# A graph network's edge counts: two counts per 16-bit cell, spans of 16 nodes

**Trace summary.** One profiled execution on the slowest core, in us unless ns is written; L12 is line 12 of the kernel. 1 busy time (PEld: TensorE's weight loads), 2 busy tenths in 40 slices (PEclk: granted clock), 3 DMA queues, 4 the chain that ended last, 5 costly groups with the idle time before them and its releaser, 6 DMA issues. The chain is left out here.

```text
span 3119.0 us, 51498 instructions
## 1 busy us (share of the span) xinstructions
PE 2204.7 (71%) x15623; PEld 1873.4 (60%) x15625; DVE 1507.0 (48%) x4417; ACT 1739.4 (56%) x1656; POOL 175.4 (6%) x101
## 2 busy tenths in 40 slices
PE   3832266566655655799999992799999950499971
PEld 1421144444433333699999992699999940499951
DVE  5975499998888777233333335233333255100001
ACT  0001114567878878566666651566666730399971
POOL 1584000000000000000000000000000010000000
PEclk9975599999988878799999996799999985799995
DMA  3321100011111111422222301422222211433302
GB/s 107 132 71 53 54 10 26 38 44 51 51 57 57 51 57 57 144 74 103 75 74 74 104 12 37 145 77 101 74 74 85 90 42 41 142 149 149 135 15 82
DMA packets 134249, 234.92 MB, mean 75 GB/s; under 512 B 24300, under 2 KB 109907, under 8 KB 127539
## 3 DMA queue, kind: packets, MB, share of 16 engines
q1 hardware_dynamic: 126420, 222.69, 20.4%
q0 software_dynamic: 7648, 9.87, 1.1%
HBM read 177.13 MB, written 55.26 MB: 75 GB/s over the span
## 5 line engine op out<-in xcount | busy, mean ns | idle before, releaser
L1250 PE MATMUL bank<-ring,parts 128*128 128x368 f32 x4998 | 905.8, 337 | 92.6 <-ACT ring L1177 75.9
L1250 PEld LDWEIGHTS bank<-ring,parts 128*128 128x128 f32 x4998 | 836.3, 190 | 121.3 <-issue 95.1
L1006 PE MATMUL bank<-hot_key,hot_low 128*128 128x392 bf16 x2352 | 528.1, 375 | 343.2 <-ACT bank L959 251.2
L1006 PEld LDWEIGHTS bank<-hot_key,hot_low 128*128 128x128 bf16 x2352 | 334.9, 148 | 536.6 <-issue 510.6
L1025 DVE TENSOR_SCALAR hot_key<-key_iota,key_steps 128x392 bf16<-128x392 bf16 x2352 | 569.2, 316 | 0.0
L1177 ACT ACTIVATE ring<-raw 128x2576 fp32r<-128x2576 uint8 x238 | 554.2, 2350 | 10.8 <-DMA raw<-counts 9.6
L957 ACT ACTIVATE staged<-bank 128x784 uint8<-128x784 f32 x391 | 321.6, 822 | 309.8 <-PE bank L1006 309.5
L1190 DVE TENSOR_TENSOR onehot<-node_iota,dst_steps 128x512 f32<-128x512 f32 x220 | 152.3, 692 | 613.9 <-PE bank L1272 613.9
L1272 PEld LDWEIGHTS bank<-onehot,edge_msg 128*128 128x128 f32 x3520 | 426.0, 193 | 8.8 <-ACT edge_msg L1166 8.8
L1272 PE MATMUL bank<-onehot,edge_msg 128*128 128x64 f32 x3520 | 420.3, 273 | 8.2 <-ACT edge_msg L1166 8.2
L1166 ACT ACTIVATE edge_msg<-bank 128x1024 f32<-128x1024 f32 x220 | 225.7, 1026 | 357.0 <-PE bank L1260 357.0
(11 more groups left out here) (206 smaller groups left out, 1110.1 us busy)
## 6 DMA issues: line engine op xcount, KB each, us to landing
raw<-counts SPq DMA_DIRECT2D x51, 2254.0 KB, 8.2
counts<-staged SPq DMA_DIRECT2D x97, 392.0 KB
attr_ring<-in_attr_tiles SPq DMA_DIRECT2D x880, 16.0 KB, 1.7
feat<-in_edge_attr SPq DMA_DIRECT2D x20, 625.0 KB
table<-nodes SPq DMA_DIRECT2D x3, 3125.0 KB
table_sb<-table SPq DMA_DIRECT2D x18, 448.0 KB, 6.5
nodes<-in_x SPq DMA_DIRECT2D x1, 3125.0 KB
x_rows<-in_x SPq DMA_DIRECT2D x1, 3125.0 KB
```

Source lines behind the costliest of these rows:

```text
L1006: last = nc.tensor.matmul(flat_banks[:, bass.ds(at, BLOCK)], hot_low[:, h, :, k], hot_key[:, h, k, :], start=False, stop=False, skip_group ...
L1250: last = nc.tensor.matmul(bank[g % 2][:, 0:GCOLS], parts[:, k * SPLIT + s, part, :], ring[:, n % CRING, s, :], start=(k == s == part == 0) ...
```

**Timings so far.**

| | before |
|---|---|
| median of 3 runs | 3117.32 us (3114.38 to 3124.91) |
| the profiled execution | 3120.74 us, span 3119.0 us |
| TensorE busy | 2204.7 us (71%), 15,623 matmuls |
| VectorE busy | 1507.0 us (48%) |
| ScalarE busy | 1739.4 us (56%) |
| mean granted TensorE clock | 0.881 of full speed |

**Computes.**

```python
def gcn_conv(x, src, dst, W, b, n_nodes):
    h = x @ W.T
    norm = dinv[src] * dinv[dst]
    out = segment_sum(h[src] * norm[:, None], dst, n_nodes)
    return out + b
...
e = relu(_bn(edge_attr @ ee_w1 + ee_b1)) @ ee_w2 + ee_b2
h = h + segment_sum(e, dst, N)
neigh = segment_sum(h[src], dst, N)
z = h + neigh          # then two dense layers with batch norm and relu
```

**Change tried.** Spans hold 16 destinations instead of 8. A cell now counts edges of two high parts, 25 apart: an edge of the first half adds 1 to it, an edge of the second half 256. The key one-hot is multiplied by that worth through a second scalar per partition, so a span has 25 x 16 = 400 columns and fills one bank. ScalarE evicts one span at a time as 16-bit integers. The dense passes read the two halves of a cell as its two bytes (bytes two apart), in eight pieces of 7 and 6 high parts instead of seven pieces of 7. The check that all edges were counted is done for each half, for which the sources are loaded and compared at the start.

```diff
-NARROW = 8
+NARROW = 16
-BLOCK = SRCS * NARROW
+PAIRS = -(-SRCS // 2)
+FIRST_HALF = PAIRS * P
+BLOCK = PAIRS * NARROW
-UNIT = 2
+UNIT = 1
-UNITRING = 4
+UNITRING = 8
-SLOT = NARROW * 64
+SLOT = BANK
-GWIN = 46
+GWIN = 23
+PIECES = ((0, 7), (7, 6), (13, 6), (19, 6), (25, 6), (31, 6), (37, 6), (43, 6))
+FIRST_PIECES = 4
...
-        counts = dram("counts", (P, NARROWS * BLOCK), U8)
+        counts = dram("counts", (P, NARROWS * BLOCK), U16)
...
+                sp.dma_start(src_all, A["src"].rearrange("(p c) -> p c", p=WINDOW)).then_inc(s_dst, 16)
...
+                link(dve, v.tensor_scalar(upper, src_all, float(FIRST_HALF), None, ALU.is_ge, ALU.add,
+                                          accum_out=col[0:WINDOW, 1:2]))
...
+                    link(dve, v.tensor_scalar(half, high, float(PAIRS), None, ALU.is_ge))
+                    link(dve, v.scalar_tensor_tensor(pair.bitcast(F32), half, -float(PAIRS), high, ALU.mult, ALU.add))
+                    link(dve, v.tensor_scalar(worth_out, half, 255.0, 1.0, ALU.mult, ALU.add))
...
+                        last = nc.scalar.activation(worth_steps[:, steps], bank[n % 2][:, SUPER:SUPER + P], ACT.Copy)
...
-        staged = sb("staged", [P, 2, STAGE, UNIT, BLOCK], U8, tail)
+        staged = sb("staged", [P, 2, STAGE, UNIT, BLOCK], U16, tail)
...
                                 last = v.tensor_scalar(hot_key[:, h, k, :], key_iota[:],
-                                                       key_steps[:, bass.ds(i * (2 * BATCH) + (h * BATCH + k), 1)], None,
-                                                       ALU.is_equal)
+                                                       key_steps[:, bass.ds(i * (2 * BATCH) + (h * BATCH + k), 1)],
+                                                       worth_steps[:, bass.ds(i * (2 * BATCH) + (h * BATCH + k), 1)],
+                                                       ALU.is_equal, ALU.mult)
...
-            raw = sb(f"raw_{layer}", [P, 2, GWIN * BLOCK], U8, tail)
+            raw = sb(f"raw_{layer}", [P, 2, GWIN * BLOCK], U16, tail)
...
-                src = raw[:, g % 2].rearrange("p (u s n) -> p s u n", u=GWIN, s=SRCS)[:, pieces[k]]
-                return ring[:, n % CRING].rearrange("p s (u n) -> p s u n", u=GWIN), src
+                at, size = PIECES[k]
+                half = k // FIRST_PIECES
+                src = raw[:, g % 2].bitcast(U8).rearrange("p (u s n c) -> p c s u n", u=GWIN, s=PAIRS, c=2)[
+                    :, half, at - half * PAIRS:at - half * PAIRS + size]
+                return ring[:, n % CRING, 0:size].rearrange("p s (u n) -> p s u n", u=GWIN), src
...
-        FIRST_PART = CHUNKS_ALL - 1
+        FIRST_PART = CHUNKS_ALL - 18
```

More of the change, by code:

```diff
@@ L31 @@
 U8 = mybir.dt.uint8
+U16 = mybir.dt.uint16
 ALU = mybir.AluOpType
@@ L85 @@
 TBUFS = 2
-CHUNKS_ALL = GROUPS * -(-SRCS // SPLIT)
+PIECES = ((0, 7), (7, 6), (13, 6), (19, 6), (25, 6), (31, 6), (37, 6), (43, 6))
+FIRST_PIECES = 4
+CHUNKS_ALL = GROUPS * len(PIECES)
+assert sum(n for _, n in PIECES) == SRCS and PIECES[FIRST_PIECES][0] == PAIRS
 CHUNK = 500
@@ L167, in program @@
         flags = sb("flags", [1, 2], I32)
+        halves = sb("halves", [1, 4])
         edge_w4 = sb("edge_w4", [P, DIM])
@@ L240, in program @@
         key_steps = sb("key_steps", [P, BSLOTS], F32, first)
+        worth_steps = sb("worth_steps", [P, BSLOTS], F32, first)
         prelude = ExitStack()
@@ L255, in program @@
         falls = acc[0:WINDOW, 2 * HROWS:3 * HROWS]
+        node_cells = nodes[:].rearrange("p w d -> p (w d)")
+        src_all, upper = node_cells[:, 0:HROWS].bitcast(I32), node_cells[:, HROWS:2 * HROWS]
         one_row = spare[0:1].rearrange("p w d -> p (w d)")
@@ L300, in _ @@
                 link(dve, v.memset(end_narrow[:, NTILES - 1:NTILES], float(BSTEPS - 1)))
-                dve.wait_ge(s_dst, 32)
+                dve.wait_ge(s_dst, 48)
                 link(dve, v.tensor_tensor(falls, dst_all, dst_next, ALU.is_gt))
+                link(dve, v.tensor_scalar(upper, src_all, float(FIRST_HALF), None, ALU.is_ge, ALU.add,
+                                          accum_out=col[0:WINDOW, 1:2]))
                 v.tensor_reduce(col[0:WINDOW, 0:1], falls, AX.X, ALU.add).then_inc(s_falls, 1)
@@ L306, in _ @@
                 v.tensor_scalar(flags[:, 0:1], bank[0][0:1, 0:1], 0.0, None, ALU.is_equal)
+                v.tensor_copy(halves[:, 1:2], bank[0][0:1, 1:2])
+                v.tensor_scalar(halves[:, 0:1], bank[0][0:1, 1:2], -1.0, float(EDGES), ALU.mult, ALU.add)
             @block.tensor
@@ L310, in _ @@
                 pe.wait_ge(s_falls, 1)
-                nc.tensor.matmul(bank[0][0:1, 0:1], col[0:WINDOW, 0:1], ones[0:WINDOW, 0:1], start=True,
+                nc.tensor.matmul(bank[0][0:1, 0:2], ones[0:WINDOW, 0:1], col[0:WINDOW, 0:2], start=True,
                                  stop=True).then_inc(s_falls_all, 1)
@@ L504, in _ @@
                 windows, limits, ends = col_int[0:CB, 1, :], limit_int[:], col_int[0:UB, 3, :]
-                link(dve, v.tensor_scalar(limits, windows[:, QUEUE - 1::QUEUE], UNIT.bit_length() - 1, None,
-                                          ALU.arith_shift_right))
-                v.tensor_scalar(limits, limits, 1.0, None, ALU.add).then_inc(s_wrow, 1)
+                link(dve, v.tensor_scalar(windows, windows, NARROWS - 1, None, ALU.min))
+                v.tensor_scalar(limits, windows[:, QUEUE - 1::QUEUE], 1.0, None, ALU.add).then_inc(s_wrow, 1)
+                dve.wait_ge(s_wrow, 1)
                 v.tensor_scalar(windows, windows, RINGWINS - 1, SLOT.bit_length() - 1, ALU.bitwise_and, ALU.logical_shift_left).then_inc(s_wrow, 1)
@@ L603, in program @@
         got_rows = got_rows.bitcast(I32)
-        made_rows, at = arena_part(at, (RB, 1, SUPER))
+        made_rows, at = arena_part(at, (RB, 1, SUPER + P))
         far_row, at = arena_part(at, (1, 1, SUPER))
-        bits_rows, at = arena_part(at, (1, 1, SUPER))
+        bits_rows, at = arena_part(at, (1, 1, SUPER + P))
         bits_rows = bits_rows.bitcast(I32)
@@ L635, in _ @@
                     if kind == "wide":
-                        v.tensor_scalar(made, whole_row, w_wide[:, j:j + 1], None, ALU.subtract).then_inc(s_made, 1)
+                        v.tensor_scalar(made[:, 0:SUPER], whole_row, w_wide[:, j:j + 1], None,
+                                        ALU.subtract).then_inc(s_made, 1)
                         continue
                     src, dst = whole_row[:, 0:P], whole_row[:, P:]
-                    low_out, key_out = made[:, 0:P], made[:, P:]
-                    low, high, outside = bits_rows[:, 0, 0, 0:P], bits_rows[:, 0, 0, P:], far_row[:, 0, 0, 0:P]
+                    low_out, key_out, worth_out = made[:, 0:P], made[:, P:SUPER], made[:, SUPER:]
+                    low, high, pair = (bits_rows[:, 0, 0, c * P:(c + 1) * P] for c in range(3))
+                    half, outside = far_row[:, 0, 0, 0:P], far_row[:, 0, 0, P:]
                     dve.wait_ge(s_made, n)
@@ L650, in _ @@
                     link(dve, v.scalar_tensor_tensor(key_out, key_out, -float(MIDDLE), outside, ALU.add, ALU.add))
-                    link(dve, v.scalar_tensor_tensor(key_out, high, float(NARROW), key_out, ALU.mult, ALU.add))
+                    link(dve, v.scalar_tensor_tensor(key_out, pair.bitcast(F32), float(NARROW), key_out, ALU.mult,
+                                                     ALU.add))
                     v.tensor_copy(low_out, low).then_inc(s_made, 1)
@@ L655, in _ @@
             def _(pe):
-                for n in range(len(blocks)):
+                for n, (kind, j) in enumerate(blocks):
                     pe.wait_ge(s_made, n + 1)
@@ L659, in _ @@
                         pe.wait_ge(s_rowcopy, n - 1)
-                    for c in range(2):
+                    for c in range(2 if kind == "wide" else 3):
                         last = nc.tensor.transpose(bank[n % 2][:, c * P:(c + 1) * P],
@@ L675, in _ @@
                         nc.scalar.activation(low_steps[:, steps], bank[n % 2][:, 0:P], ACT.Copy)
-                        last = nc.scalar.activation(key_steps[:, steps], bank[n % 2][:, P:SUPER], ACT.Copy)
+                        nc.scalar.activation(key_steps[:, steps], bank[n % 2][:, P:SUPER], ACT.Copy)
+                        last = nc.scalar.activation(worth_steps[:, steps], bank[n % 2][:, SUPER:SUPER + P], ACT.Copy)
                     last.then_inc(s_rowcopy, 1)
@@ L979, in _ @@
                         half, k = n // STAGE % 2, n % STAGE
-                        end = act.value_load(unit_row[0:1, n:n + 1], min_val=1, max_val=BSTEPS)
+                        if n < UNITS - 1:
+                            end = act.value_load(unit_row[0:1, n:n + 1], min_val=1, max_val=BSTEPS)
+                        else:
+                            end = (BITERS + 1) * 2 * BATCH // QUEUE
                         if k == 0:
@@ L1090, in dense_pass @@
```

(30 more changed lines are left out.)

**After the run.** The edit saved 3.1% of the run time.

The kernel after takes 3020.96 us (median of 4 runs, 3018.4 to 3023.17), against 3116.56 us (4 runs): a ratio of 0.969, 95% interval 0.967 to 0.971, so 96 us faster. The forecast was 2932 us in a range of 2885 to 3035.

A forecast was written before the change was run, and what follows sets the result against it. The prediction took VectorE to bound the counting stage's dense part and the TensorE-ScalarE handover its sparse part. It summed 3117 - 215 (stage) + 20 (second scalar) + 10 (dense passes) = 2932 us, range 2885 to 3035.

The forecast's parts named there:

- The handover of evictions and clears holds VectorE back late in the stage: Late counting stage: the handover between TensorE and ScalarE bounds it, with VectorE 78% and ScalarE 80% busy.
- Fewer steps at the early pace, 215 us off the stage: Counting stage: 1,968 steps, 384 fewer, at 0.33 us each are 650 us, so it loses about 215 us.
- ScalarE leaves the path: Counting stage: 391 evictions and 391 clears of 400 columns at 0.45 us each, 350 us in all, no longer bound it.
- I charge 20 us for the second tile scalar: Key one-hot: a second scalar from a tile at 60 ns gives 118 us back; 20 charged, since reads may overlap.
- A second operation is free: Key one-hot: a second operation with immediates costs nothing, 226 ns against 227 for one.
- The second tile scalar throws the key one-hot out of its fast form, at 260 ns more, 3430 us: Strongest way to slower: 260 ns more, 1,968 times, 510 us, kernel near 3430 us; slower by over 0.3% given 0.09.
- 10 us for the dense passes: Three dense passes: same matmuls, conversions in 136 pieces instead of 119 with bytes at stride two, 10 us charged.
- The extra preparation cancels: Preparation: the extra work about cancels against three fewer index blocks.

**Why the range held and the likeliest time was 89 us too low.**

- **Main cause of the measured time.** The kernel got 96 us faster because its counting stage got 125.7 us shorter (861.8 to 736.1 us from the first to the last key one-hot), and the stage is the sum of two opposite effects. Without the second scalar per partition, which carries the worth of an edge (1 or 256), the stage takes 658.6 us, 203 us less than before; the second scalar gives 77.5 us back. In the 203 us VectorE works 119 us less, for 384 fewer steps, and idles 89 us less, counted to the end of the last matmul (207 us in all). No run separates the fewer steps from ScalarE's lighter work.
- **"The handover of evictions and clears holds VectorE back late in the stage": right, as two partial runs show.** With the old kernel's clears cut to 16 of 784 columns, VectorE's wait for TensorE fell from 127.3 to 64.2 us and the kernel by 66 us. With the old kernel's spans evicted one at a time, the wait fell to 86.9 us and the kernel by 41 us, and ScalarE was then 97% busy late in the stage. Neither run removes the whole wait. In the kernel after it is 9.2 us, but part of that is the second scalar: without it the wait is 42.0 us. TensorE's granted clock in the stage rose too, from 0.90 to 0.97; it was not tested alone.
- **"Fewer steps at the early pace, 215 us off the stage": right without the second scalar.** With the worth as an immediate, so that each key one-hot reads one scalar from a tile, the stage took 203 us less than before and the kernel 2942 us.
- **"ScalarE leaves the path": only with the second scalar.** TensorE's wait for cleared banks fell from 251.2 to 33.3 us in the kernel after. With the worth as an immediate VectorE is faster, and this wait is 107.1 us.
- **"I charge 20 us for the second tile scalar": the step that failed.** The forecast named 60 ns and 118 us as the full price, and took 20 in the hope that the reads overlap. They do not: a key one-hot takes 256, 317 and 378 ns with none, one and two scalars from a tile. Putting the worth back from an immediate to a tile scalar raised the kernel from 2942 to 3021 us, 79 us. Of the full price, 1,968 x 0.061 = 120 us, a third went into waits that would have been there otherwise. The same scalar added to the kernel before cost 47 us of 144 for the same reason: late in the stage VectorE was idle anyway. The range held because it left room for the full price: 2932 + 118 - 20 = 3030 us, and its upper end is 3035.
- **"A second operation is free": right.** With two operations, 400 columns and one scalar from a tile the key one-hot took 317 ns, against 316 with one operation and 392 columns.
- **"The second tile scalar throws the key one-hot out of its fast form, at 260 ns more, 3430 us": did not happen.** The second scalar cost 61 ns, as much as the first, at 400 columns (317 to 378) and at 392 (316 to 378, with the second operation). The 288 against 227 ns that the forecast started from are 61 ns too, at 128 columns, so the price does not grow with the columns. The Trainium skill's "VectorE: DVE Perf Modes" (The perf-mode tier table) gives 693 ns for 2,048 bf16 columns of such an operation at four per cycle; an estimate from it for 400 columns at 0.96 GHz is 693 - 1,648 / 3.84 = 264 ns. The 256 ns measured without tile scalars agree.
- **"10 us for the dense passes": too low by 8.** The dense region grew by 18.5 us. The bytes at stride two, which the charge was for, cost nothing: the pieces with 2,576 columns took 2,350 ns in both kernels, those with 2,208 took 2,041. In the traces TensorE waits more for the features of the edge messages, whose work now comes with smaller pieces: the next fences show 8.8 us against 0.3 in the first pass, and 7.8 against 0.9 in the second. That is 15 of the 18.5 us. It was read from the traces, not tested alone.
- **"The extra preparation cancels": off by 7 us.** The first key one-hot starts 7.1 us later, although the index blocks fell from 19 to 16. VectorE's first comparison of the edges now waits 12.6 us, until the sources are loaded; before, it waited 7.1 us for the destinations alone. The end of the kernel was 4.7 us longer, unexplained.

TensorE's waits in the first dense pass before, then after, each with the line on the features (attr_ring) in the second pass last (line, what it waited for: us in total, times, longest):

```profile
PE bank L1250 <- ACT ring L1174: 16.6, 1, 16.6
PE bank L1272 <- ACT edge_msg L1166: 3.8, 1, 3.8
PE bank L1260 <- DMA attr_ring<-in_attr_tiles: 0.3, 1, 0.3
...
PE bank L1260 <- DMA attr_ring<-in_attr_tiles: 0.9, 1, 0.9
```

```profile
PE bank L1264 <- ACT ring L1184: 19.8, 1, 19.8
PE bank L1274 <- DMA attr_ring<-in_attr_tiles: 8.8, 4, 7.1
PE bank L1286 <- ACT edge_msg L1176: 3.9, 1, 3.9
...
PE bank L1274 <- DMA attr_ring<-in_attr_tiles: 7.8, 5, 6.9
```

With the terms as measured, the forecast's sum reads: 203.2 us off the stage for spans and evictions, 77.5 us back for the second scalar, 18.5 us in the dense passes and 9.6 us at the edges (+7.1, -2.2, +4.7): 3117 - 203.2 + 77.5 + 18.5 + 9.6 = 3019 us, against 3021 measured.

**What to carry to other kernels.**

When one operand more is added to a small operation that runs thousands of times, its fixed price counts, not its work per column. Take the price from a row with and without such an operand, multiply it by the count, and discount it only where the engine is shown to be idle: here two thirds of it were paid in the new kernel and one third in the old one.

A busy share that falls along a stage (VectorE's from 96% to 78% here) is a sign that a handover takes over there. Here it helped to hand over smaller units, even at more work for the engine that evicts, and to give that engine less work; the time then went back to the engine that works per step.

Compare an engine's busy and idle time before and after, but do not read equal work as unchanged work. Here 119 us of work went with the fewer steps and 112 us came back with the second scalar, and only the run without that scalar shows it.

**What the runs showed of the hardware.**

- A VectorE operation of one tensor and scalars pays 61 ns for each scalar that it reads per partition from a tile, and pays for the second as much as for the first: 256, 317 and 378 ns for 400 bf16 columns with none, one and two. At 128 columns it was 227 and 288 ns with none and one. The Trainium skill's "ScalarE: Activation LUTs" (What ACT_TABLE_LOAD costs) states about 93 ns for each such operand on ScalarE. The traces agree as far as they go: with a bias per partition a ScalarE operation took 677 ns for 500 columns of PSUM, and a plain copy 586, so 91 ns more, but the two also differ in the function and in a running sum.

```profile
L774 ACT ACTIVATE acc<-bank 128x500 f32<-128x500 f32 x36 | 20.0, 586 | 66.3 <-PE bank L766 65.6
...
L1457 ACT ACTIVATE acc<-bank,cols 128x500 f32<-128x500 f32 x24 | 16.2, 677 | 13.9 <-PE bank L1438 12.5
```

- ScalarE reads bytes at a stride of two as fast as packed bytes: 2,350 ns for 2,576 columns in both kernels (the old kernel's line first).

```profile
L1177 ACT ACTIVATE ring<-raw 128x2576 fp32r<-128x2576 uint8 x238 | 554.2, 2350 | 10.8 <-DMA raw<-counts 9.6
...
L1187 ACT ACTIVATE ring<-raw 128x2576 fp32r<-128x2576 uint8 x34 | 79.9, 2350 | 9.5 <-DMA raw<-counts 9.5
```

- Evicting 400 columns of PSUM as 16-bit integers took 502 ns, and 392 columns as 8-bit integers took 507 ns in the old kernel with its spans evicted one at a time: the wider output cost nothing.

```profile
L957 ACT ACTIVATE staged<-bank 128x392 uint8<-128x392 f32 x782 | 396.4, 507 | 208.3 <-PE bank L1009 192.2
```
